# Node passes of a four-layer graph network: mean and variance from per-tile statistics operations

### What does this kernel compute?

```python
h = jnp.maximum(_layernorm(x, axis=-1), 0.0)     # over the 64 channels of each node
x = x + layer(h, ...)                            # _L0 (gated), _L1 (MLP), _L2 (attention, 2 rounds), _L3 (degree-scaled)
# _L0 returns segment_sum(m, dst) + h
# _L3 scales h by deg_out ** -0.5, ends in a batch norm and an elu, and returns h + that
```

### What does the change do?

A new class takes the mean and the variance. DVE runs one `bn_stats` for each tile of 64 channels, which leaves count, mean and summed squared deviation of the even and of the odd elements. For 28 tiles at once (two groups) DVE joins the halves: five small operations, and a root on ACT. The result is a factor `rstd` and an `offset` for every node and tile. ACT then computes `relu(x * rstd + offset)` in one operation for each tile, for all 14 tiles of a group in layer 3 and for 11 in layers 0 and 2, where DVE does the other three by a multiply-and-add for each tile and one maximum for the group. POOL no longer subtracts. In layer 3 the scaling by degree leaves ACT: POOL does four tiles of a group in one operation and DVE the other ten, one by one. The sums, squares and centred copies fall away, with their buffers. Removed lines of DVE are cut here; they are in the listing above.

```diff
+class NodeStats:
+    def __init__(self, nc, ctx, tag, acc3, eps):
+        self.nc, self.acc3, self.eps = nc, acc3, eps
+        def sb(name, shape):
+            return [ctx.enter_context(nc.sbuf_tensor(f"{name}{tag}_{k}", shape, F32)) for k in range(2)]
+        self.moments = sb("moments", [P, 2 * GRP, 6])
+        self.pair_sum, self.apart = sb("pair_sum", [P, 2 * GRP, 2]), sb("apart", [P, 2 * GRP])
+        self.var, self.rstd, self.offset = (sb(n, [P, 2 * GRP]) for n in ("var", "rstd", "offset"))
+        self.n_stat, self.n_half, self.n_apart, self.n_var, self.n_std, self.n_inv, self.n_ready = (
+            ctx.sem(f"{n}{tag}") for n in ("n_stat", "n_half", "n_apart", "n_var", "n_std", "n_inv", "n_ready"))
+    def take(self, dve, p, first, last):
+        k = p % 2
+        if first == 0:
+            need(dve, self.n_var, p - 1)
+        for b in range(first, last):
+            ins = self.nc.vector.bn_stats(self.moments[k][:, b, :], self.acc3[:, p * 2 * GRP + b, :])
+        if last == 2 * GRP:
+            ins.then_inc(self.n_stat, 1)
+    def halves(self, dve, p):
+        k = p % 2
+        even, odd = self.moments[k][:, :, 1:3], self.moments[k][:, :, 4:6]
+        dve.wait_ge(self.n_stat, p + 1)
+        need(dve, self.n_ready, p - 1)
+        self.nc.vector.tensor_tensor(self.pair_sum[k][:, :, :], even, odd, ALU.add)
+        self.nc.vector.tensor_tensor(self.apart[k][:, :], self.moments[k][:, :, 1], self.moments[k][:, :, 4], ALU.subtract).then_inc(self.n_half, 1)
+    def between(self, dve, p):
+        k = p % 2
+        dve.wait_ge(self.n_half, p + 1)
+        need(dve, self.n_std, p - 1)
+        self.nc.vector.scalar_tensor_tensor(out=self.var[k][:, :], in0=self.apart[k][:, :], scalar=C / 4.0, in1=self.apart[k][:, :],
+                                            op0=ALU.mult, op1=ALU.mult).then_inc(self.n_apart, 1)
+    def whole(self, dve, p):
+        k = p % 2
+        dve.wait_ge(self.n_apart, p + 1)
+        self.nc.vector.tensor_tensor(self.var[k][:, :], self.var[k][:, :], self.pair_sum[k][:, :, 1], ALU.add).then_inc(self.n_var, 1)
+    def root(self, act, p, used, count):
+        k = p % 2
+        act.wait_ge(self.n_var, p + 1)
+        need(act, self.n_ready, p - 1)
+        need(act, used, count)
+        self.nc.scalar.activation(self.rstd[k][:, :], self.var[k][:, :], ACT.Sqrt, bias=self.eps[:, 0:1], scale=1.0 / C).then_inc(self.n_std, 1)
+    def invert(self, dve, p):
+        k = p % 2
+        dve.wait_ge(self.n_std, p + 1)
+        self.nc.vector.reciprocal(self.rstd[k][:, :], self.rstd[k][:, :]).then_inc(self.n_inv, 1)
+    def move(self, dve, p):
+        k = p % 2
+        dve.wait_ge(self.n_inv, p + 1)
+        self.nc.vector.scalar_tensor_tensor(out=self.offset[k][:, :], in0=self.pair_sum[k][:, :, 0], scalar=-0.5, in1=self.rstd[k][:, :],
+                                            op0=ALU.mult, op1=ALU.mult).then_inc(self.n_ready, 1)
...
-    SUMS_ON_ACT = layer in (1, 2)
+    ON_ACT = GRP if layer == 3 else GRP - 3
+    ON_POOL = 4
...
-        mean, var, rstd = sb("mean", [P, GRP]), sb("var", [P, GRP]), sb("rstd", [P, GRP])
-        xc, sq, h = (sb(n, [P, GRP, C]) for n in ("xc", "sq", "h"))
+        stats = NodeStats(nc, ctx, layer, acc3, eps)
+        h = sb("h", [P, GRP, C])
...
+        def free(eng, g):
+            k = g % DEEP
+            if layer != 3:
+                need(eng, n_out[k], outs * (g // DEEP))
+            if layer in (0, 3):
+                need(eng, n_add, g - DEEP + 1)
+            if layer == 3:
+                need(eng, n_dg, g - DEEP + 1)
+                need(eng, n_dg_pool, g - DEEP + 1)
+        def have_h(eng, g):
+            eng.wait_ge(n_act, g + 1)
+            if ON_ACT < GRP:
+                eng.wait_ge(n_max, g + 1)
 
...
+                def take(p, first, last):
+                    if layer == 0 and first % GRP == 0:
+                        g = 2 * p + first // GRP
+                        dve.wait_ge(S["s_x"][(min((g + 1) * GRP, FULL) - 1) // X_LOAD], 16)
                         if g == G - 1:
                             dve.wait_ge(S["s_x"][-1], 16)
+                    stats.take(dve, p, first, last)
+                def apply(g):
+                    k, p = g % DEEP, g // 2
+                    free(dve, g)
+                    dve.wait_ge(stats.n_ready, p + 1)
+                    for b in range(ON_ACT, GRP):
+                        of = slice(g % 2 * GRP + b, g % 2 * GRP + b + 1)
+                        ins = nc.vector.tensor_scalar(h[k][:, b, :], acc3[:, g * GRP + b, :], stats.rstd[p % 2][:, of], stats.offset[p % 2][:, of],
+                                                      ALU.mult, ALU.add)
+                    ins.then_inc(n_moved, 1)
+                def rectify(g):
                     k = g % DEEP
+                    dve.wait_ge(n_moved, g + 1)
+                    nc.vector.tensor_scalar(h[k][:, ON_ACT:, :], h[k][:, ON_ACT:, :], 0.0, None, ALU.max).then_inc(n_max, 1)
+                def by_degree(g):
+                    k = g % DEEP
+                    dve.wait_ge(n_act, g + 1)
+                    need(dve, n_out[g % TWO], outs * (g // TWO))
+                    for b in range(ON_POOL, GRP):
+                        ins = nc.vector.tensor_scalar(hd[g % TWO][:, b, :], h[k][:, b, :], dsc[:, g * GRP + b:g * GRP + b + 1], None, ALU.mult)
+                    ins.then_inc(n_dg, 1)
+                for p in range(G // 2 + 2):
+                    now, last = p < G // 2, 1 <= p <= G // 2
+                    if now:
+                        take(p, 0, 4)
+                    if last:
+                        stats.halves(dve, p - 1)
+                    if now:
+                        take(p, 4, 8)
+                    if last:
+                        stats.between(dve, p - 1)
+                    if now:
+                        take(p, 8, 12)
+                    if last:
+                        stats.whole(dve, p - 1)
+                    if layer == 3 and p >= 2:
+                        by_degree(2 * (p - 2))
+                    if now:
+                        take(p, 12, 14)
+                        take(p, 14, 20)
+                    if last:
+                        stats.invert(dve, p - 1)
+                    if now:
+                        take(p, 20, 24)
+                    if last:
+                        stats.move(dve, p - 1)
+                    if now:
+                        take(p, 24, 28)
+                    if layer == 3 and p >= 2:
+                        by_degree(2 * (p - 2) + 1)
+                    if layer != 3 and last:
+                        apply(2 * (p - 1))
+                        apply(2 * (p - 1) + 1)
+                        rectify(2 * (p - 1))
+                        rectify(2 * (p - 1) + 1)
...
             @block.gpsimd
             def _(pool):
-                def centre(g):
-                    pool.wait_ge(n_mean, g + 1)
-                    need(pool, n_h, g - DEEP + 1)
-                    nc.gpsimd.tensor_tensor(xc[g % DEEP][:, :, :], acc3[:, tiles(g), :], bc(mean[g % DEEP]), ALU.subtract).then_inc(n_cent, 1)
-
                 def add_h(g):
                     k = g % DEEP
-                    pool.wait_ge(n_h, g + 1)
+                    have_h(pool, g)
                     x = acc3[:, tiles(g), :]
                     if layer == 3:
                         need(pool, n_out[g % TWO], outs * (g // TWO))
                     nc.gpsimd.tensor_tensor(x if layer == 0 else xs[g % TWO][:, :, :], x, h[k][:, :, :], ALU.add).then_inc(n_add, 1)
-                for g in range(G + 4):
-                    if g < G and not SUMS_ON_ACT:
-                        centre(g)
-                    if layer in (0, 3) and g >= 4:
-                        add_h(g - 4)
+                def by_degree(g):
+                    pool.wait_ge(n_rec, 3)
+                    nc.gpsimd.tensor_tensor(hd[g % TWO][:, 0:ON_POOL, :], h[g % DEEP][:, 0:ON_POOL, :],
+                                            wide(dsc[:, g * GRP:g * GRP + ON_POOL], 2, C), ALU.mult).then_inc(n_dg_pool, 1)
+                if layer in (0, 3):
+                    for g in range(G):
+                        add_h(g)
+                        if layer == 3:
+                            by_degree(g)
...
+                def apply(g):
+                    k, p = g % DEEP, g // 2
+                    act.wait_ge(stats.n_ready, p + 1)
+                    free(act, g)
+                    for b in range(ON_ACT):
+                        of = slice(g % 2 * GRP + b, g % 2 * GRP + b + 1)
+                        ins = nc.scalar.activation(h[k][:, b, :], acc3[:, g * GRP + b, :], ACT.Relu, bias=stats.offset[p % 2][:, of],
+                                                   scale=stats.rstd[p % 2][:, of])
+                    ins.then_inc(n_act, 1)
+                for p in range(G // 2 + 1):
+                    if p >= 1:
+                        apply(2 * (p - 1))
+                    if p < G // 2:
```

(26 more changed lines are left out.)

### What did one profiled run look like?

The page is one execution under the profiler, slowest core; times in us unless marked ns, Lnnn a source line. Parts: engine busy times, 40 slices in busy tenths (PEclk is TensorE's granted clock), DMA queues, the critical chain, the costliest instruction groups (busy, mean ns, idle before and its releaser), DMA issues. The chain is left out here.

```text
span 5311.8 us, 130250 instructions
## 1 busy us (share of the span) xinstructions
PE 3756.7 (71%) x35399; PEld 2787.8 (52%) x35399; DVE 3400.6 (64%) x7082; ACT 2730.8 (51%) x6934; POOL 3309.9 (62%) x3318
## 2 busy tenths in 40 slices
PE   1088885688824999938987599996599892144464
PEld 1077765566623777726753277774477551133342
DVE  6767769588885333357879643333887889633366
ACT  1178876455564444427852144443588226633337
POOL 3777753577715666608869776662487787677710
PEclk6599998899967999969999899998799996555575
DMA  7366645554545444413334444443133334422214
GB/s 150 87 152 150 151 115 146 141 126 126 128 152 156 110 111 110 110 45 104 120 97 102 105 111 110 110 110 88 58 121 112 93 91 116 115 52 53 53 57 152
DMA packets 1086851, 583.54 MB, mean 110 GB/s; under 512 B 620249, under 2 KB 1023333, under 8 KB 1084946
## 3 DMA queue, kind: packets, MB, share of 16 engines
q1 hardware_dynamic: 928804, 466.20, 32.1%
q0 software_dynamic: 62976, 64.61, 6.7%
q10 hardware_dynamic: 94932, 51.22, 3.3%
HBM read 341.00 MB, written 240.17 MB: 109 GB/s over the span
## 5 line engine op out<-in xcount | busy, mean ns | idle before, releaser
L2026 ACT ACTIVATE leak_l<-tp_l,bcat 128x512 f32<-128x512 f32 x980 | 609.6, 685 | 744.8 <-PE tp_l L1994 744.8
L1192 POOL DMA_INDIRECT z_e<-h_d,src_i x784 | 787.9, 1005 | 239.0 <-issue 233.6
L1035 PE MATMUL part_e<-split_e,hot_e 128*128 128x128 f32 x2352 | 422.0, 336 | 469.6 <-DVE split_e L1007 431.4
L1994 PE MATMUL tp_l<-zT_l,wcat 64*128 64x256 f32 x3136 | 681.0, 384 | 5.1 <-DVE zT_l L2048 4.9
L1994 PE MATMUL tp_l<-zT_l,wswap_l 64*128 64x256 f32 x3136 | 678.4, 384 | 0.0
L1035 PEld LDWEIGHTS part_e<-split_e,hot_e 128*128 128x128 f32 x2352 | 374.2, 239 | 519.6 <-issue 465.9
L1192 POOL DMA_INDIRECT z_l<-g_d,src_i x392 | 401.4, 1024 | 224.1 <-PE zTp_l L1232 128.3
L2048 DVE COPY zT_l<-zTp_l 128x512 f32<-128x512 f32 x196 | 135.5, 691 | 632.3 <-PE zTp_l L1232 632.3
L1192 POOL DMA_INDIRECT z_l<-h_d,src_i x392 | 400.8, 1023 | 223.0 <-PE zTp_l L1232 127.2
L1994 PEld LDWEIGHTS tp_l<-zT_l,wcat 64*128 64x128 f32 x3136 | 503.2, 188 | 57.9 <-issue 36.6
L1994 PEld LDWEIGHTS tp_l<-zT_l,wswap_l 64*128 64x128 f32 x3136 | 503.2, 188 | 44.2
(11 more groups left out here) (416 smaller groups left out, 9520.8 us busy)
## 6 DMA issues: line engine op xcount, KB each, us to landing
m_d<-m_m SPq DMA_DIRECT2D x196, 256.0 KB
h_d<-h SPq DMA_DIRECT2D x56, 448.0 KB, 3.5
relb_e<-rel_d SPq DMA_DIRECT2D x196, 128.0 KB
near_e<-h_d SPq DMA_DIRECT2D x392, 64.0 KB
m_d<-m_e ACTq DMA_DIRECT2D x196, 128.0 KB
near_e<-g_d SPq DMA_DIRECT2D x392, 64.0 KB
relb_l<-rel_d SPq DMA_DIRECT2D x196, 128.0 KB
near_l<-h_d SPq DMA_DIRECT2D x392, 64.0 KB
```

Source lines behind the costliest of these rows:

```text
L1035: mm = self.nc.tensor.matmul(part, self.hots[u % self.deep][:, t, :], self.split[u % 2][:, t, :, :], start=True, stop=True)
L1192: self.nc.gpsimd.indirect_dma_start(out=self.z[n % RINGS][:, t, :], out_offset=None, in_=self.source[0:(TILES + 1) * P, :], in_offset=bass ...
L1994: mm = nc.tensor.matmul(tp[:, bank, cols], left[rows, q, :], zT[r][rows, HALVES[not from_source]], start=(from_source or q > 2), stop=True ...
L2026: nc.scalar.activation(leak[k][:, q, :].rearrange("p (s x) -> p s x", s=2), of, ACT.Relu, bias=bcat[:, 0, q:q + 1], scale=1.0 - SLOPE).the ...
```

### How long did it take before?

| | us |
|---|---|
| median of 3 runs (5309.31 to 5315.47) | 5312.65 |
| the profiled execution, its own time | 5313.6 |
| the profiled execution, its span | 5311.8 |
| busy: PE, DVE, ACT, POOL | 3756.7, 3400.6, 2730.8, 3309.9 |
| layer 0 pass: first sum on DVE to the start of the last add on POOL | 79.1 to 214.5 |
| layer 2 pass: first to last issue of a store of `x` or `h` | 1516.4 to 1620.7 |
| layer 3 pass: first add on POOL to the start of the last scaling on ACT | 4438.5 to 4570.4 |

### What happened to the run time?

Change in run time: +0.28%.

The changed kernel is slightly slower: 5330.19 us (median of 9 runs, 5324.89 to 5338.34) beside 5316.96 us for the kernel before in as many runs. The ratio is 1.0028, with a 95% interval of 1.0019 to 1.0037. The forecast was 5256 us: 57 us less than before, where 13 us more came out.

The account below looks back on a forecast made before the run. DVE was taken to bound the passes, in layer 3 with the store buffers; gains of 32, 3 and 22 us in layers 0, 2 and 3, about 57, gave 5256 us, range 5215 to 5318.

Parts of the forecast that it names:

- The statistics: On DVE in the three passes: 392 operations at 0.14 to 0.15 us from start to start, 55 to 59 us.
- strongest way to a slower kernel: DVE operations not overlapping, full 0.22 us each: about 130 us in layers 0 and 2, 165 in layer 3; 5365 us total.
- The joining about 18 us a pass: On DVE in each pass: 14 times six small operations with their waits, about 18 us.
- ACT needs 95.8 us for 390 tiles, so about 80 us for 308: ACT's tile operations in layers 0 and 2, priced from the profile's 390 tiles: about 80 us for 308.
- In layer 3, with 280 scalings at 0.14, about 115 us: DVE's total work in the layer 3 pass, including 280 scalings by degree at 0.14 us: about 115 us.
- Held by its two store buffers: Layer 3 pass falls from about 143 to 120 us, held by its two store buffers as much as by DVE.
- the sum: Gains added over the passes of layers 0, 2 and 3: 32 + 3 + 22, about 57 us off.
- Layer 2 within 5 us: Layer 2 pass stays within 5 us, since DVE gains little and stores flow at 211 GB/s.
- layer 0 faster: Layer 0 pass falls from about 138 to 106 us, with some 10 us of filling and draining.

### Why was the prediction wrong?

The main cause: in the last pass (layer 3), DVE's scalings by degree and its joining operations (those that make factor and offset from the statistics) run beside POOL's adds, and a scaling or an offset that meets an add is held until the add ends. ACT waits for these operations. That pass went from 156.1 to 181.6 us, 25.5 more, while layer 0 gave back 18.2 and layer 2 lost 6.4. With POOL's add cut to one tile in 14, the pass took 151.6 us and the program 5304 us instead of 5330. With the adds whole and only moved behind the scalings, it took 170.9 us and the program 5317. With the old pass in layer 3 alone, the program took 5310, beside 5319 for the kernel before.

A second cause keeps the forecast gain away even without the collisions: an operation of ACT on one tile costs more than the forecast took.

- **The statistics: right.** The forecast took 0.14 to 0.15 us from start to start for a 128x64 operation on DVE, 55 to 59 us a pass. It was 0.142 us and 55.5 to 56.0. Its strongest way to a slower kernel, 0.22 us without overlap, did not happen; the slower time came another way.
- **"The joining about 18 us a pass": right only without POOL.** These are six operations on DVE for each pair of groups (the description of the change says five). They took 17.4 us in layer 2, but 41.2 in layer 0 and 31.0 in layer 3, where they met POOL's adds.
- **"ACT needs 95.8 us for 390 tiles, so about 80 us for 308": wrong.** Those 390 tiles were copies with one factor for each partition; the new operation has a factor and an offset. An operation of ACT on one tile lasts 248 ns without such operands (the squares before), 333 with one and 425 with two, and the start-to-start time went from 0.245 to 0.336 us, so that 308 tiles took 103.4 us. The Trainium skill, in "ScalarE: Activation LUTs" (section "What ACT_TABLE_LOAD costs"), gives about 93 ns for each per-partition pointer operand; the trace agrees, with 85 and 92. ACT became the limit of layer 2, 105 us busy where it was 99, which fits the 6 us lost there. In layer 0 it is busy for 107 of 123 us, where 106 were forecast for the whole pass; DVE is busy for 108 there, 23.8 of it in joins beyond their time in layer 2. In layer 3 ACT's 392 tiles took 131 us, and this set the 151.6 us with the short add; the forecast was 120.
- **"In layer 3, with 280 scalings at 0.14, about 115 us" of DVE: wrong, and decisive.** Free of POOL a scaling is 0.170 us, ten in 1.70. Beside an add ten take 4.04, the first alone 2.17, and the 28-column offset takes 1.18 us on average instead of 0.17. DVE was busy for 161 us, not 115. The forecast had the sign before it: it quoted 2.37 us for a multiply beside POOL against 1.09 without, and carried that price to none of the new operations. The Trainium skill, in "SBUF — State Buffer" (section "Who interferes with whom"), states that a DVE operation with two SBUF inputs contends with a POOL operation that reads SBUF, that one in a mode that uses both ports contends with POOL too, with the later of the two fully blocked, and that an operation with at most one input outside those modes does not contend. The trace agrees that one is fully blocked and that some operations do not contend: a scaling took 2.17 us beside an add of 2.08, while the longest of 392 statistics in that pass took 0.227. It does not show that the later one blocks: by the recorded starts the held scaling began 0.05 us before the add (4510.34 and 4510.39).
- **"Held by its two store buffers": wrong.** In the changed kernel's layer 3 no engine's wait is put down to a store; POOL waited 25.8 us for them before. What holds the pass is a loop that the sum did not have: ACT's group releases a scaling on DVE, which stands ahead of the offset that ACT's next group needs. ACT waited 28.3 us for it. Moving the scalings behind the offset only turned this into a wait of 40.1 us for the variance, so the loop matters as long as DVE is blocked in it.
- **Layer 2 within 5 us: missed by a little** (+6.4, where a gain of 3 stood in the sum), and **layer 0 faster: right in sign**, 18 us where about 32 were forecast. The pass of layer 3 was also taken as 143 us before, and it was 156.1; and 143 to 120 would be 23 us, where the sum has 22.

Faster ACT was no remedy by itself. With the offset and the rectifying left out, the ACT tile fell to 0.243 us, but the program took 5340 us: POOL's adds came earlier and met DVE's own tiles in layer 0 and more of its scalings in layer 3, and only layer 2 became shorter.

### What carries over to other kernels?

Price an operation by its operands as well as by its shape: a row of an operation with one per-partition operand does not price one with two. Where DVE and POOL run together, ask of every new DVE operation whether it was slower beside POOL in the trace at hand, and look at which events release both at once; one short operation can take on nearly the whole length of POOL's. Work moved from one engine to another also moves its waits: draw the loop between the engines before adding up their busy times.

### What did the runs show of the hardware that was not expected?

- A blocked DVE operation ends with POOL's (within 0.05 us in the iteration shown), so the loss is set by what is left of POOL's operation, not by its own length: 28 columns took 1.36 us beside a 2.09 us add, and 1.59 at most in the changed kernel. The adds themselves kept to 2.07 to 2.10 us on average in the layer 3 of all kernels with the new pass and a whole add.
- It is not always DVE that is held. In layer 0 of the kernel before, POOL's adds took 2.89 us on average, beside DVE's multiplies (one add started at 131.24 us, the multiply ended at 132.23 and the add at 134.16); the same adds took 2.07 to 2.14 us in layer 0 of the changed kernel and of the one with one operand on ACT.
- Such collisions were there before the change: in the old layer 3 the 28 multiplies took 66.3 us, and 30.6 in layer 2, where POOL is idle. The change did not bring them in; it put the held operations into the loop that ACT waits on.
- A multiply-and-add on DVE with two per-partition operands starts every 0.235 us (19.7 us for 84), a multiply with one every 0.170. Whether the second operand or the second arithmetic step costs this was not tried by itself.
- The pass of layer 0 became about 14 us longer when ACT became 28 us faster (137.4 against 123.0 us), as POOL's adds were released at another moment.
